# Two-layer convolution in fp16 halves: the image index innermost, and a reordered start

**Profile.** The page is one execution under the profiler, slowest core; times in us unless marked ns, Lnnn a source line. Parts: engine busy times, 40 slices in busy tenths (PEclk is TensorE's granted clock), DMA queues, the critical chain, the costliest instruction groups (busy, mean ns, idle before and its releaser), DMA issues.

```text
span 240.3 us, 4153 instructions
## 1 busy us (share of the span) xinstructions
PE 232.7 (97%) x1441; PEld 144.9 (60%) x1441; DVE 211.6 (88%) x461; ACT 153.2 (64%) x329; POOL 4.4 (2%) x12
## 2 busy tenths in 40 slices
PE   4999999999999999999999999999999999999995
PEld 4855666565565665556666665556666665655554
DVE  4999999799999899999999998999997459978943
ACT  5889799897598487998637592527358004569210
POOL 1000000230000000000000000000000000000000
PEclk9999999999999999999999999999999999999999
DMA  6980022310034000003602000152020002521023
GB/s 215 371 342 4 23 66 55 75 47 0 3 102 112 3 1 0 3 0 106 205 4 98 0 4 0 45 162 108 1 101 0 0 0 64 149 100 66 37 98 98
DMA packets 8709, 17.24 MB, mean 72 GB/s; under 512 B 3312, under 2 KB 5616, under 8 KB 8688
## 3 DMA queue, kind: packets, MB, share of 16 engines
q1 hardware_dynamic: 7712, 16.64, 21.0%
q10 hardware_dynamic: 976, 0.34, 0.5%
HBM read 5.57 MB, written 4.72 MB: 43 GB/s over the span
## 4 chain that ended last, share of the span: by engine, by line
PE 67%; DVE 23%; ACT 4%; issue 4%; DMA 1%; DVEq 0%; ACTq 0%
PE banks L1479 33%; PE banks L1496 33%; DVE X L797 4%; DVE lo L764 2%; DVE whl L566 2%; DVE work L561 1%; DMA prm<-in_w 1%; DVE s L734 1%; ACT arg L1179 1%; DVE partU L750 1%; DVE s L497 1%; DVE s L737 1%; ACT junk L1099 1%; DVE s L743 1%; DVE arg L549 1%
## 5 line engine op out<-in xcount | busy, mean ns | idle before, releaser
L1479 PE MATMUL banks<-hi,whl 128*128 128x360 f16 (+4 forms) x576 | 99.1, 320 | 1.1 <-ACT whl L1183 0.6
L1479 PEld LDWEIGHTS banks<-hi,whl 128*128 128x128 f16 x576 | 55.9, 99 | 36.0 <-ACT whl L1183 1.2
L1479 PE MATMUL banks<-lo,whl 128*128 128x376 f16 (+4 forms) x288 | 51.6, 320 | 0.5 <-DVE lo L764 0.5
L1099 ACT ACTIVATE junk<-X 128x576 bf16<-128x576 f32 x56 | 38.1, 681 | 2.1 <-DVE X L797 0.5
L1479 PEld LDWEIGHTS banks<-lo,whl 128*128 128x128 f16 x288 | 28.0, 98 | 17.9 <-DVE lo L764 1.1
L1496 PE MATMUL banks<-lo,wh 128*128 128x384 f16 (+1 forms) x165 | 31.8, 323 | 0.0
L1496 PE MATMUL banks<-hi,wl 128*128 128x384 f16 (+1 forms) x165 | 31.8, 323 | 0.0
L1496 PE MATMUL banks<-hi,wh 128*128 128x384 f16 (+1 forms) x165 | 31.8, 323 | 0.0
L1155 ACT CAST hi<-work 128x416 f16<-128x416 f32 x32 | 16.6, 537 | 19.9 <-PE banks L1496 14.1
L1155 ACT CAST hi<-s 128x384 f16<-128x384 f32 x32 | 15.3, 509 | 18.3 <-DVE s L731 12.2
L1145 ACT ACTIVATE work<-work,gof,gsc 128x26 f32<-128x26 f32 (+1 forms) x48 | 23.3, 576 | 3.6 <-DVE gof L662 3.6
(11 more groups left out here) (138 smaller groups left out, 231.5 us busy)
## 6 DMA issues: line engine op xcount, KB each, us to landing
X<-in_x SPq DMA_DIRECT2D x8, 576.0 KB, 9.5
out<-X SPq DMA_DIRECT2D x7, 576.0 KB, 3.0
work<-X SPq DMA_DIRECT2D x8, 432.0 KB, 3.8
whl<-work SPq DMA_DIRECT2D x24, 64.0 KB, 2.0
work<-X SPq DMA_DIRECT2D x8, 144.0 KB, 3.6
stage<-in_w SPq DMA_DIRECT2D x1, 640.0 KB, 7.3
work<-X SPq DMA_DIRECT2D x32, 12.0 KB, 2.3
out<-X SPq DMA_DIRECT2D x1, 384.0 KB, 2.6
```

What stands on the lines that cost most here:

```text
L1099: nc.scalar.activation(waste, image(n, m), function, accum_out=sums[c][:, col:col + 1]).then_inc(sums_done[c], 1)
L1479: ins = nc.tensor.matmul(dst[:, :, o0:o1], w[1][:, i, t * P:(t + 1) * P], src[:, :, o0 + dx:o1 + dx], start=(first and part == 0 and t == ...
```

**Timings so far.**

| what | value |
|---|---|
| executions | 241.98, 242.14 and 411.67 us; median 242.14 us |
| the profiled execution | 242.1 us, its span 240.3 us |
| busy, share of the span | TensorE 97%, VectorE 88%, ScalarE 64%, GpSimd 2% |
| weight loads of TensorE, overlapping its matmuls | 144.9 us |
| granted TensorE clock | full in every slice |
| layer 1 matmuls (L1479), busy | 99.1 us (high halves moving) and 51.6 us (low halves moving) |
| layer 2 matmuls (L1496), busy | 3 x 31.8 us |
| ScalarE over one image (L1099), mean of one | 681 ns; normalising (L1132) 658 ns |
| longest wait of TensorE | 3.1 us, for the tables at the start |

**Task.**

```python
x = x + _L0_conv_ref(_gn(x), L0_conv_weight, L0_conv_bias)   # 9x9, zero padding
x = x + _L1_conv_ref(_gn(x), L1_conv_weight)                 # 5x5, reflect padding, written as an FFT
```

```python
c, s = cos(rad), sin(rad)
a = c*c*sx2 + s*s*sy2;  b = c*s*(sx2 - sy2);  d = s*s*sx2 + c*c*sy2
det = a*d - b*b
ia, ib, id_ = d/det, -b/det, a/det
q = ia*xx*xx + 2.0*ib*xx*yy + id_*yy*yy
ker = exp(-0.5*q);  ker = ker / sum(ker)
```

**Modification.** The pair's columns are ordered x, then image: the host transposes x and the output so, and every view of one image (`m`) becomes a view with stride 2. A tap's shift is then 2 elements times the shift in x, and a run of the moving operand covers both images. The first layer's coefficients are made from the sine and cosine of the doubled angle. The warming matmuls read a tile set by GpSimd instead of the loaded table, and are 8 instead of 6. ScalarE copies stream 1's weights (`high_kernel(1)`) ahead of normalising the first image. The remaining edits write the same change of order at the other places.

```diff
@@ -96,7 +96,7 @@
 
 JUNK = C * KB2 * RB * K2 // 2
 
-WARMING = 6
+WARMING = 8
 
 PLAIN_BANK, PLAIN_ROWS = 3, 2
 
...
@@ -283,7 +282,7 @@
             return X[:, n * PAIR:(n + 1) * PAIR]
 
         def image(n, i):
-            return pair(n).rearrange("p (t m x) -> p t m x", t=T, m=IMG)[:, :, i, :]
+            return pair(n).rearrange("p (t x m) -> p t x m", t=T, m=IMG)[:, :, :, i]
 
         def dram_pair(dram, n):
             return dram[:, n * PAIR:(n + 1) * PAIR]
...
@@ -448,8 +447,8 @@
 
             def angles():
                 dve.wait_ge(prm_loaded, 16)
-                done(ts(turn[:, 0, :], prm[:, :, 2], 1.0 / 360.0, None, ALU.mult))
-                done(ts(turn[:, 1, :], prm[:, :, 2], 1.0 / 360.0, 0.25, ALU.mult, ALU.add))
+                done(ts(turn[:, 0, :], prm[:, :, 2], 1.0 / 180.0, None, ALU.mult))
+                done(ts(turn[:, 1, :], prm[:, :, 2], 1.0 / 180.0, 0.25, ALU.mult, ALU.add))
                 stage_end()
                 done(ts(rnd[:, :, :], turn[:, :, :], ROUND, None, ALU.add))
                 stage_end()
@@ -464,30 +463,30 @@
 
                 mul = ALU.mult
                 by_axis = prm[:, :, 0:2].rearrange("p o a -> p a o")
-                done(stt(wq[:, :, :], by_axis, -2.0, by_axis, mul, mul))
+                done(stt(wq[:, :, :], by_axis, -4.0, by_axis, mul, mul))
                 stage_end()
-                done(nc.vector.reciprocal(q[:, 8:10, :], wq[:, :, :]))
+                done(nc.vector.reciprocal(q[:, 2:4, :], wq[:, :, :]))
                 stage_end()
-                done(tt(q[:, 5, :], q[:, 9, :], q[:, 8, :], ALU.subtract))
+                done(tt(q[:, 1, :], q[:, 2, :], q[:, 3, :], ALU.subtract))
+                MARK["half difference"] = count[0]
+                done(tt(q[:, 0, :], q[:, 2, :], q[:, 3, :], ALU.add))
                 dve.wait_ge(sin_done, 1)
-                done(tt(scq[:, :, :], sc[:, :, :], sc[:, :, :], mul))
-                done(tt(q[:, 0, :], sc[:, 0, :], sc[:, 1, :], mul))
-                stage_end()
-                done(tt(q[:, 1:5, :].rearrange("p (a b) o -> p a b o", a=2), q[:, 8:10, :].unsqueeze(2).to_broadcast([P, 2, 2, C]),
-                        scq[:, :, :].unsqueeze(1).to_broadcast([P, 2, 2, C]), mul))
-                done(stt(q[:, 10, :], q[:, 0, :], -2.0, q[:, 5, :], mul, mul))
-                stage_end()
-                done(tt(q[:, 6:8, :], q[:, 1:3, :], q[:, 4:2:-1, :], ALU.add))
+                dve.wait_ge(dve_w, MARK["half difference"])
+                done(tt(q[:, 4:6, :], sc[:, :, :], q[:, 1, :].unsqueeze(1).to_broadcast([P, 2, C]), mul))
                 stage_end()
 
             def exponent_parts():
 
                 mul = ALU.mult
                 dve.wait_ge(tab_loaded, 16)
+                done(tt(q[:, 6, :], q[:, 0, :], q[:, 5, :], ALU.add))
+                done(tt(q[:, 7, :], q[:, 0, :], q[:, 5, :], ALU.subtract))
+                MARK["axes"] = count[0]
+                done(tt(bt[:, :, :], per_row(yy_t), per_chan(q[:, 4, :]), mul))
+                dve.wait_ge(dve_w, MARK["axes"])
                 done(tt(centre, per_row(yy2_t), per_chan(q[:, 6, :]), mul))
                 done(tt(ak[:, :, :], squares_t.unsqueeze(2).to_broadcast([P, PAD1, C]),
                         q[:, 7, :].unsqueeze(1).to_broadcast([P, PAD1, C]), mul))
-                done(tt(bt[:, :, :], per_row(yy_t), per_chan(q[:, 10, :]), mul))
                 stage_end()
 
             def offsets(first, last):
@@ -502,7 +501,7 @@
             def exponents(first, last):
                 btf = bt[:, :, :].rearrange("p e o -> p (e o)")
                 for t in range(first, last):
-                    done(stt(arg[:, t, :], btf, float(t - PAD1), ca[:, PAD1 - t - 1, :], ALU.mult, ALU.add))
+                    done(stt(arg[:, t, :], btf, -2.0 * (t - PAD1), ca[:, PAD1 - t - 1, :], ALU.mult, ALU.add))
                 MARK["exponents", first] = count[0]
 
             def outer_blocks(part):
@@ -605,8 +604,8 @@
 
             def first_means():
                 dve.wait_ge(plain_mm, IMG)
-                sums_of = banks[:, PLAIN_BANK, 0:QI * PLAIN_ROWS * W].rearrange("p (i y) -> p i y", i=QI)
-                step(nc.vector.tensor_reduce(first_mean, sums_of, AX_X, ALU.add))
+                sums_of = banks[:, PLAIN_BANK, 0:QI * PLAIN_ROWS * W].rearrange("p (n y m) -> p n m y", n=2, m=IMG)
+                step(nc.vector.tensor_reduce(first_mean.rearrange("p (n m) -> p n m", m=IMG), sums_of, AX_X, ALU.add))
                 step_landed()
                 step(stt(msq[1][:, :], first_mean, -1.0, first_mean, ALU.mult, ALU.mult))
 
...
@@ -695,7 +694,7 @@
                 dve.wait_ge(small[1], SMALL)
                 dve.wait_ge(pads_zero, 2)
                 for t in range(TILES1):
-                    dst = P1[:, TILES1 * h + t, :].rearrange("p (r m x) -> p r m x", m=IMG, x=W)[:, 1 - t:ROWS1 - t, m, :]
+                    dst = P1[:, TILES1 * h + t, :].rearrange("p (r x m) -> p r x m", m=IMG, x=W)[:, 1 - t:ROWS1 - t, :, m]
                     src = image(h, m)[:, (M1 - 1) * t:(M1 - 1) * t + ROWS1 - 1, :]
                     ins = ts(dst, src, gsc[1][:, i:i + 1], gof[1][:, i:i + 1], ALU.mult, ALU.add)
                 ins.then_inc(norm_done[1], 1)
...
@@ -1240,9 +1239,8 @@
             opposite_rows()
             first_stream1()
             high_half(1, 0, 0)
-            normalise1(0, range(1))
             high_kernel(1)
-            normalise1(0, range(1, 2))
+            normalise1(0, range(2))
             high_half(1, 0, 1)
             high_kernel_two()
             normalise1(0, range(2, 3))
@@ -1374,11 +1372,11 @@
 
         @block.gpsimd
         def _(pool):
+            nc.gpsimd.memset(ones[:, :], 1.0 / P).then_inc(ones_set, 1)
             for h in range(2):
                 nc.gpsimd.memset(P1[:, TILES1 * h, 0:ROW], 0.0)
                 nc.gpsimd.memset(P1[:, TILES1 * h + 1, (ROWS1 - 1) * ROW:], 0.0).then_inc(pads_zero, 1)
             nc.gpsimd.memset(bias_c[2][:, :], 0.0).then_inc(consts_set, 1)
-            nc.gpsimd.memset(ones[:, :], 1.0 / P).then_inc(ones_set, 1)
 
             def normalise_last(qd):
 
...
@@ -1421,10 +1419,10 @@
 
                 pe.wait_ge(x_loaded[n], 16)
                 part = PLAIN_ROWS * ROW
-                dst = banks[:, PLAIN_BANK, n * part:(n + 1) * part].rearrange("p (m t x) -> p t m x", m=IMG, x=W)
+                dst = banks[:, PLAIN_BANK, n * part:(n + 1) * part]
                 steps = T // PLAIN_ROWS
                 for k in range(steps):
-                    src = pair(n)[:, k * part:(k + 1) * part].rearrange("p (t m x) -> p t m x", m=IMG, x=W)
+                    src = pair(n)[:, k * part:(k + 1) * part]
                     ins = nc.tensor.matmul(dst, group_t, src, start=(k == 0), stop=(k == steps - 1))
                 ins.then_inc(plain_mm, 1)
 
...
@@ -1474,9 +1472,9 @@
                         if qd == 0 and first and part == 0 and i == 2 and t == STEPS2[1][1] - 1:
                             pe.wait_ge(wh1_done, casts(2))
                         dx = t - PAD1
-                        o0, o1 = max(0, -dx), W - max(0, dx)
-                        src = xbuf[1][:, i, :].rearrange("p (r x) -> p r x", x=W)
-                        ins = nc.tensor.matmul(dst[:, :, o0:o1], w[1][:, i, t * P:(t + 1) * P], src[:, :, o0 + dx:o1 + dx],
+                        y0, y1 = IMG * max(0, -dx), IMG * (W - max(0, dx))
+                        src = xbuf[1][:, i, :].rearrange("p (r y) -> p r y", y=ROW)
+                        ins = nc.tensor.matmul(dst[:, :, y0:y1], w[1][:, i, t * P:(t + 1) * P], src[:, :, y0 + IMG * dx:y1 + IMG * dx],
                                                start=(first and part == 0 and t == taps[0]),
                                                stop=(last and part == 2 and t == taps[-1]))
                 if last:
@@ -1484,16 +1482,16 @@
 
             def conv2(n, k, bank, rows):
                 i = S2[k]
-                dst = banks[:, bank, 0:(rows.stop - rows.start) * W].rearrange("p (r x) -> p r x", x=W)
+                dst = banks[:, bank, 0:(rows.stop - rows.start) * ROW].rearrange("p (r y) -> p r y", y=ROW)
                 for part, (wbuf, xbuf) in enumerate(((wh, hi), (wh, lo), (wl, hi))):
                     if part == 0:
                         pe.wait_ge(hi_done[2], 4 * n + k + 1)
                     if part == 1:
                         pe.wait_ge(lo_done[2], 4 * n + k + 1)
-                    src = xbuf[2][:, i, :].rearrange("p (r x) -> p r x", x=W2)
+                    src = xbuf[2][:, i, :].rearrange("p (r y) -> p r y", y=ROW2)
                     for t in range(K2):
                         j = K2 - 1 - t
-                        ins = nc.tensor.matmul(dst, wbuf[2][:, i, j * P:(j + 1) * P], src[:, rows, t:t + W],
+                        ins = nc.tensor.matmul(dst, wbuf[2][:, i, j * P:(j + 1) * P], src[:, rows, IMG * t:IMG * t + ROW],
```

(32 more changed lines are left out.)

**Estimate beforehand.** The prediction took TensorE, busy 97% of the span, to bound the kernel from its first convolution matmul on. It summed 242.1 - 0.6 (start) - 1.3 (layout) = 240.2 us, expected between 237.8 and 242.4.

**After the run.** Change in run time: -0.33%.

| kernel | median, us | all | ratio to before, 95% interval |
|---|---|---|---|
| before | 242.09 | 241.90 to 242.88, one of 411.67 | |
| after | 240.95 | 240.74 to 242.88, 20 runs | 0.9967 (0.9953 to 0.998) |

The kernel became 0.3% faster: about 1.1 us by the medians, and 0.8 us by the ratio, which weighs all executions but the slow one of 411.67 us. It is a real change, and a small one. The forecast was 240.2 us, a gain of 1.9.

A forecast was written before the change was run, and what follows sets the result against it.

The forecast's parts named there:

- TensorE is the bound, and only an earlier start or cheaper matmuls help: Whole kernel from the first convolution matmul: TensorE busy 97%, so only earlier convolutions or cheaper matmuls save time.
- The first convolution 0.9 us earlier, 0.6 us of it kept: Kernel start: first convolution near 17.7 instead of 18.61 us, 0.9 earlier, of which about 0.6 us counts.
- the 0.4 us that was forecast: Kernel start: warming on constants lets TensorE's near-row matmuls, from 15.27 us before, begin about 0.4 us earlier.
- 17.7: Kernel start: forecast time in us of the first convolution, after near-row matmuls that begin about 0.4 us earlier.
- stream 2's rounded half would gain less: Kernel start: stream 2's rounded half still waits for two normalised images on ScalarE, so about 0.6 us is kept.
- Cheaper matmuls, 1.3 us: Layers 1 and 2: 576 matmuls cheaper by 3.5 ns, 2.0 us if all goes; 1.3 counted, since ends are modelled.
- the odd shift: Taps of layers 1 and 2: a shift by an odd number costs about 3.5 ns per matmul; all offsets become even.
- ScalarE can absorb its slower views: Stride-2 reads and writes of single images: they fall on ScalarE, busy 64%, which can absorb a little.
- The rival that the prediction named, activations longer by a tenth: Each stage: ScalarE's one-image activations grow by a tenth, halves reach TensorE late, 244 us; no chance of its own given.

**Why the prediction was right in direction and wrong in size.**

**What happened.** The kernel went from 242.09 to 240.95 us, a ratio of 0.9967 (0.9953 to 0.998). Three terms make it, by the lowest times of kernels that differ in one part each: the start gave 0.75 us, TensorE's cheaper matmuls 1.29 us, and ScalarE's stride-2 views took 0.93 us back. 0.75 + 1.29 - 0.93 = 1.11 us. The terms are steps of one chain and must add up; what tests them is the new layout alone with the old start, which gave 0.24 us where 1.29 - 0.93 = 0.36 was due. The main cause of the small gain is thus that the strides on ScalarE took back most of what the layout gave TensorE. By the ratio the gain is 0.8 us and not 1.1, because TensorE ran at half its pace for longer at the start of some executions, and 8 of the 20 took 242.2 us or more; the prediction had no term for that either.

**TensorE is the bound, and only an earlier start or cheaper matmuls help.** This step of the prediction held for the later part, where the lead over the kernel before grows from 0.22 us at 111 us to 1.29 us at 229 us by cheaper matmuls. It held less well from 25 to 80 us, where VectorE is busy 92 to 99%: TensorE's waits between 25 and 112 us rose from 1.0 to 2.5 us. They were 2.2 us with the new layout and the old start, and 1.5 us with the new start, TensorE's new operands and unit-stride views of one image.

**The first convolution 0.9 us earlier, 0.6 us of it kept.** It began 1.16 us earlier (17.45 for 18.61), and with the start edits alone the kernel took 241.27 us against 242.23: lowest against lowest 0.75 us less, by the ratio (0.9978) 0.5. The mechanism was right, and so was the size within what these two say. The near rows moved by the 0.4 us that was forecast; that the convolution came at 17.45 and not at 17.7 is because it starts where the last near-row matmul lets it, 0.16 us ahead of that matmul's modelled end. Casting stream 1's weights first is, alone, worth 0.43 us by the lowest times (241.68 us median against 242.46). That stream 2's rounded half would gain less was right too: it moved from 19.98 to 19.40 us, half of the first convolution's lead.

**Cheaper matmuls, 1.3 us.** Right in size, 1.29 us, from 241.10 us with the old operands to 239.81 us with the new ones, both with ScalarE at unit stride; but partly by luck. The prediction worked out 2.0 us and cut it to 1.3 because the ends of matmuls are modelled. Their starts show that the matmuls did become about 2.2 us cheaper: summed over neighbours less than 0.2 us apart, the distances are 1.4 us less in layer 1 and 0.8 in layer 2. What kept part of it from the end is that TensorE then waits more for the others, and the prediction had no such term. The reason was given as the odd shift, and that was only part of it. Rounding every odd offset of what is read down in the old layout made layer 2 cheaper (165.0 to 162.5 ns from one matmul to the next) and left layer 1's odd taps at 327 and 320 ns. There it is the run of odd length that costs: 376 columns in eight runs of 47 took 326 ns, as long as 384 columns (325), and 360 in runs of 45 as long as 368 (319 each). With both images in a run every length is even, and 376, 368 and 360 columns take 322, 318 and 315 ns. The number of runs hardly matters: 368 columns take 319 ns in eight runs and 318 in four. The Trainium skill, "Advanced Engine Details and Errata", section "Memory Cachelines", says of the PSUM that every two consecutive elements should be contiguous for best throughput; the rows of layer 1 agree, 326 against 322 ns, though no run separates the odd run that is written from the odd run that is read. Layer 2's operand in PSUM was contiguous all along, and its gain came from the offset in SBUF.

**ScalarE can absorb its slower views. This is the step that failed.** The prediction gave the stride-2 views no price, because ScalarE is busy 64% of the span. They cost 0.93 us: with every view of one image at unit stride again, and nothing else changed, the lowest time fell from 240.74 to 239.81 us (0.7 us by the ratios, 0.9937 against 0.9967). Without that cost the median would have been near 240.0 us, next to the forecast of 240.2. The activations over one image rose from 681 to 734 ns, 8%, and the normalising ones from 658 to 687 and 912 to 981 ns. VectorE's sums over one image did not (746 and 745 ns). The average hid where ScalarE's stand: from 25 to 60 us ScalarE is busy 88 to 90% in the kernel before, and VectorE's low halves and TensorE's next matmuls stand behind its high halves and sums. The sums of the statistics, put back to unit stride alone, returned 0.47 us of the 0.93 by the lowest times and 0.6 of 1.5 us by the traces. That ScalarE's length reaches TensorE by way of VectorE is read from the waits; what is measured is the cost. The rival that the prediction named, activations longer by a tenth, was the right mechanism and was priced about four times too high (244 us, 3.8 above the forecast). A likely reason is that ScalarE has room later on (busy 37% from 170 to 200 us); that was not tested apart.

The Trainium skill, "SBUF — State Buffer", section "Specifications (TRN2)", says that the lines of SBUF are 16 bytes, that two hits in a line are needed for full bandwidth, and that each cross to a new line pays a penalty. A float32 row at stride 2 has two elements in 16 bytes, so by the two hits alone the views would have cost nothing and the time would have been about 240.0 us (an estimate: 240.95 less the 0.93 measured). VectorE agrees with that, 746 against 745 ns. ScalarE does not, 734 against 681 ns, and the measurement decides; a stride of 2 crosses twice as many lines, and ScalarE's rows fit the penalty in kind.

**What to carry to other kernels.**

Price a layout on every engine that touches the tensor, and price it in the stage where that engine is fullest: here 8% on the activations over one image of an engine busy 64% on average ate 0.9 of a 2.0 us gain. For TensorE, give the moving runs an even start and an even length; for a tensor that ScalarE reads one image at a time this can cost as much as it brings, so look for a layout that has even runs without a stride. When a lead at the start does not reach the end, take its size at three or four points of both timelines: the stretch in which it shrinks tells where to look, and a kernel with one engine's part put back names the engine.

**What the runs showed of the hardware.**

- ScalarE on float32 in SBUF at a stride of two elements: 734 against 681 ns for 576 elements, 981 against 912 ns for 624. VectorE's sum over 576 float32 took 745 against 746 ns.
- In layer 2 of the kernel before, a tap whose eight runs of 48 columns begin at an odd element takes 168.3 ns to the next start, and 162.5 ns when it is rounded down to an even one. An fp16 matmul with eight runs of 47 columns takes as long as one with 384 columns (326 and 325 ns).
- In layer 2 the new layout is not the cheapest. From one matmul to the next it has 163.3 ns (15 matmuls from 230.36 to 232.81 us) for 384 columns in four runs of 96; eight runs of 48 with even offsets have 162.5, the old layout 165.0. Why the longer runs are the slower of the two stays open.
- In the traces, what sets the upper group of executions apart is TensorE's pace in the first 10 us, and not the loading of x. The kernel after with its views of one image put back to unit stride took 239.8 to 240.0 or 241.2 to 241.7 us, and its traced execution was of the upper group. Its 24 matmuls that sum x took 6.36 us instead of the 4.14 of the kernel after's trace, and the first matmul of the statistics came at 11.98 instead of 9.49 us. TensorE waited for x as long in both, 1.0 and 0.9 us ahead of these matmuls, and not between them. But the matmuls themselves were slower: up to 10.36 us they start 0.32 us apart, behind it 0.16 us apart, as all but the first do in the kernel after (timeline of the upper execution; then the same line of both by its durations in ns, min/median/max, the upper one first).

```profile
5.79 6.36 PE L1426 MATMUL banks<-X,tab 128*128 128x192 f32 x24 [1.02 <-DMA X<-in_x]
11.98 0.28 PE L1411 MATMUL banks<-sums,tab 128*128 128x4 f32 x2
```

```profile
L1426 PE MATMUL banks<-X,tab x24: 326/527/658, 5.8 to 11.8; 128*128 128x192 f32 x24
```

```profile
L1426 PE MATMUL banks<-X,tab x24: 326/326/401, 5.5 to 9.3; 128*128 128x192 f32 x24
```

Half the pace is what the lower of TensorE's two levels (1.2 against 2.4 GHz) would give, though the profile's windows print a granted clock of 1.00 for this stretch too. The faster pace begins at 6.1 us in the kernel before, at 4.1 us in the kernel after, at 9.1 us in an execution of 242.41 us with the start edits alone, and at 7.6 us in one of 242.10 us with the layout alone. In all of these TensorE had been warming before it summed x. Why the pace rises late in some executions stays open. For the kernel after it matters as much as the strides do: its 8 upper executions took 242.2 us or more, as long as the kernel before or longer.
